# Text rows and layer 0's masks on ScalarE's DMA queue; feed-forward loads after the last weight of layer 0

### What is the reference?

```python
def _L0_attn_ref(data, weight, mask):          # layer 1's is the same, with a bias
    block_mask = mask.reshape(nb, 32, kb, 32).astype(jnp.float32).sum(axis=(1, 3)) > 0
    elem_mask = jnp.repeat(jnp.repeat(block_mask, 32, axis=0), 32, axis=1)
    return jnp.einsum('bsk,nk->bsn', data, weight * elem_mask)   # weight 1024 x 1024

h = _L0_tok_ref(log_dt, Lambda, x, 1024)       # (16, 128, 1024): sum over 64 states of W * exp(dt * Lambda * pos)
h = jnp.concatenate([h, txt], axis=1)          # 77 text rows for each of 16 batches
h = h + _L0_attn_ref(_layernorm(h), L0_attn_weight, L0_attn_mask)
h = h + _L0_ffn_ref(_layernorm(h), ...)        # SwiGLU, 1024 -> 512 -> 1024, tokens and weights as 8-bit integers
h = h + _L1_attn_ref(_layernorm(h), L1_attn_mask, L1_attn_weight, L1_attn_bias)
h = h + _L1_ffn_ref(_layernorm(h), ...)        # 1024 -> 2752 -> 1024, 4-bit codes times absmax, plus rank-16 terms
```

### Which lines change?

ScalarE issues the text rows and layer 0's eight masks before anything else of its program; SyncE no longer issues them, and issues layer 0's weights right behind its small loads. GpSimd waits for the last weight chunk of layer 0 before it issues the feed-forward loads. Nothing else is changed. (`KC` is 8; the long `return` lines are cut.)

```diff
--- before.py
+++ after.py
@@ -395,6 +395,9 @@
             nc.sync.wait_ge(summed, k - KC + 1)
         nc.sync.dma_start(masks[k], io[f"am{k // KC}"][k % KC]).then_inc(mask_loaded[k], 16)
 
+    def load_first_mask(k):
+        nc.scalar.dma_start(masks[k], io["am0"][k]).then_inc(mask_loaded[k], 16)
+
     def load_weight(k):
         if k >= KC:
             nc.sync.wait_ge(summed, k + 1)
@@ -442,7 +445,7 @@
         wv = chunk(KC + k).rearrange("p (g i) -> p g i", i=BW)
         nc.vector.tensor_tensor(wv, wv, on[:, k].unsqueeze(2).to_broadcast([P, NG, BW]), ALU.mult).then_inc(masked_right, 1)
 
-    return dict(load_mask=load_mask, load_weight=load_weight, ...)
+    return dict(load_mask=load_mask, load_first_mask=load_first_mask, w_loaded=w_loaded, load_weight=load_weight, ...)
 
 
@@ -773,9 +776,7 @@
             mix["load"]()
             for dst, src in ((ident32, "ident"), (ones_blocks, "ones_blocks"), (own_group, "own_group"), (offs, "nf4_offs")):
                 nc.sync.dma_start(dst[:], io[src][:]).then_inc(tables, 16)
-            nc.sync.dma_start(hs[:, 0:TXT_TILES], io["txt"].rearrange("(t p) n -> p t n", p=P)).then_inc(txt_loaded, 16)
             for k in range(KC):
-                prep["load_mask"](k)
                 prep["load_weight"](k)
             load_constants(smooth_consts, (ig, "ig"), (iu, "iu"))
             load_constants(inner_consts, (sg, "sg"), (su, "su"), (ii, "ii"))
@@ -1022,6 +1023,9 @@
                     act.wait_ge(turned, turn_order["turn_inter", t - 1] + 1)
                 A(qi[:], xi[:], ACT.Relu, scale=-1.0, bias=qtop[:]).then_inc(qi_ready, 1)
 
+            nc.scalar.dma_start(hs[:, 0:TXT_TILES], io["txt"].rearrange("(t p) n -> p t n", p=P)).then_inc(txt_loaded, 16)
+            for k in range(KC):
+                prep["load_first_mask"](k)
             act.wait_ge(pow_const, 1)
             act.wait_ge(tables, 16 * 4)
             in_places({
@@ -1040,7 +1044,7 @@
             pool.wait_ge(pow_const, 1)
 
             def load_ffn(t, q, i):
-
+                pool.wait_ge(prep["w_loaded"][KC - 1], 16)
                 G.dma_start(wg, io["wg"].rearrange("(k p) n -> p k n", p=P)).then_inc(ffn_loaded, 16)
                 G.dma_start(wu, io["wu"].rearrange("(k p) n -> p k n", p=P)).then_inc(ffn_loaded, 16)
                 G.dma_start(wd[:], io["wd"].rearrange("(k p) n -> p k n", p=P)).then_inc(down_loaded, 16)
```

More of the change, by code:

```diff
@@ L443, in mask_right @@
         nc.vector.tensor_tensor(wv, wv, on[:, k].unsqueeze(2).to_broadcast([P, NG, BW]), ALU.mult).then_inc(masked_right, 1)
-    return dict(load_mask=load_mask, load_weight=load_weight, sum_mask=sum_mask, spread=spread, spread_sum=spread_sum, sum_blocks=sum_blocks, switch=switch,
+    return dict(load_mask=load_mask, load_first_mask=load_first_mask, w_loaded=w_loaded, load_weight=load_weight, sum_mask=sum_mask, spread=spread, spread_sum=spread_sum, sum_blocks=sum_blocks, switch=switch,
                 mask_first=mask_first, mask_off=mask_off, mask_right=mask_right, masked=masked, masked_right=masked_right, summed=summed, on_ready=on_ready)
```

### What did one profiled run look like?

One profiled execution on the slowest core, in us unless ns is written; L12 is line 12 of the kernel. 1 busy time (PEld: TensorE's weight loads), 2 busy tenths in 40 slices (PEclk: granted clock), 3 DMA queues, 4 the chain that ended last, 5 costly groups with the idle time before them and its releaser, 6 DMA issues.

```text
span 471.1 us, 4990 instructions; the slowest of 8 cores (467.2 to 471.1 us)
## 1 busy us (share of the span) xinstructions
PE 408.2 (87%) x1718; PEld 218.1 (46%) x1718; DVE 346.7 (74%) x495; ACT 294.3 (62%) x358; POOL 185.8 (39%) x125
## 2 busy tenths in 40 slices
PE   0202999898589999985999999999999999999996
PEld 0201556443244545452555555555545555555553
DVE  2699945488868798459399999897999999950000
ACT  0499226963643655248499899997998888830000
POOL 3210004469678275202145454455454554541000
PEclk9999999999979999997999999999999999999999
DMA  5999999796400103019974999777787788400000
GB/s 103 300 272 232 221 180 309 258 314 171 158 1 0 46 13 79 0 36 249 207 181 146 257 218 252 180 223 194 210 234 208 217 214 204 123 19 0 18 19 18
DMA packets 25882, 73.97 MB, mean 157 GB/s; under 512 B 4208, under 2 KB 7792, under 8 KB 25856
## 3 DMA queue, kind: packets, MB, share of 16 engines
q1 hardware_dynamic: 23248, 70.50, 54.6%
q0 software_dynamic: 2608, 3.15, 4.9%
HBM read 75.10 MB, written 1.68 MB: 163 GB/s over the span
## 4 chain that ended last, share of the span: by engine, by line
PE 48%; issue 4%; POOL 1%; DMA 1%; DVE 0%; SPq 0%; DVEq 0%; POOLq 0%
PE acc L1497 26%; PE acc L1451 20%; POOL w_attn L363 1%; DMA un_pool<-in_absmax 1%; PE acc L1473 1%; PE acc L1463 0%; PE acc L1480 0%; DVE nf_o L1414 0%; SPq L290 0%; DVEq L1256 0%; POOLq L352 0%
## 5 line engine op out<-in xcount | busy, mean ns | idle before, releaser
L328 ACT ACTIVATE nf_work<-nf_work,offs 128x1024 f32<-128x1024 f32 (+1 forms) x129 | 132.7, 1064 | 9.6 <-DVE nf_work L342 8.3
L342 DVE SCALAR_TENSOR_TENSOR nf_work<-nf_codes,nf_work 128x1024 f32<-128x1024 int32 (+1 forms) x114 | 126.8, 1167 | 5.9 <-ACT nf_work L328 5.8
L1451 PE MATMUL acc<-w_gu,w_attn 128*128 128x410 f32 x240 | 88.4, 525 | 1.0 <-ACT nf_x L1375 0.8
L1451 PEld LDWEIGHTS acc<-w_gu,w_attn 128*128 128x128 f32 x240 | 45.7, 194 | 39.4 <-issue 36.7
L1497 PE MATMUL acc<-nf_x,un_pool 128*128 128x410 f32 x176 | 61.5, 508 | 0.0
L1497 PE MATMUL acc<-nf_x,w_attn 128*128 128x410 f32 x176 | 61.0, 507 | 0.0
L363 POOL TENSOR_TENSOR w_attn<-w_attn,un_pool 128x1024 f32<-128x1024 f32 x16 | 37.7, 2359 | 54.3 <-DVE w_attn L342 54.3
L1193 PE MATMUL ly_pO<-w_attn,ly_xnt 128*128 128x512 f32 x128 | 56.9, 596 | 1.5 <-ACT ly_xnt L988 1.5
L1497 PEld LDWEIGHTS acc<-nf_x,un_pool 128*128 128x128 f32 x176 | 33.2, 189 | 28.0 <-issue 28.0
L1497 PEld LDWEIGHTS acc<-nf_x,w_attn 128*128 128x128 f32 x176 | 33.4, 190 | 27.3 <-issue 27.3
L1051 POOL TENSOR_TENSOR ly_mv<-ly_mv,ly_mhalf 128x1 f32<-128x1 f32 x16 | 11.7, 730 | 80.2 <-DVE ly_mv L830 80.2
(11 more groups left out here) (205 smaller groups left out, 588.0 us busy)
## 6 DMA issues: line engine op xcount, KB each, us to landing
nf_codes<-in_codes SPq DMA_DIRECT2D x30, 512.0 KB, 5.0
un_pool<-in_absmax SPq DMA_DIRECT2D x48, 256.0 KB, 5.7
w_attn<-in_am SPq DMA_DIRECT2D x16, 512.0 KB, 13.9
w_attn<-in_aw SPq DMA_DIRECT2D x16, 512.0 KB, 11.8
nf_absmax<-in_absmax SPq DMA_DIRECT2D x28, 256.0 KB, 5.8
w_attn<-in_codes SPq DMA_DIRECT2D x6, 512.0 KB, 7.1
nf_codes<-in_codes SPq DMA_DIRECT2D x8, 384.0 KB, 4.9
un_pool<-in_absmax SPq DMA_DIRECT2D x10, 192.0 KB, 4.9
```

The lines of the kernel that those rows point to most:

```text
L328: nc.scalar.activation(work[:, 0:n], (codes if i == 0 else work)[:, 0:n], ACT.Prelu, scale=scale, bias=offs[:, i:i + 1], alpha=leak).then_ ...
L342: nc.vector.scalar_tensor_tensor(out=(slots[u % len(slots)] if last else work)[:, 0:n], in0=codes[:, 0:n], scalar=offset, in1=work[:, 0:n] ...
L1451: last = mm(y, w[:, k * P:(k + 1) * P], xt[:, k], start=(k == 0 and (not odd or u == 1)), stop=(k == KC - 1 and odd))
```

### How long did it take before?

| what | before |
|---|---|
| device time, median of 3 runs (lowest, highest) | 496.35 us (470.17, 521.94) |
| the profiled execution: span of the slowest core | 471.1 us |
| spans of the 8 cores in it | 467.2 to 471.1 us |
| busy: TensorE, VectorE, ScalarE, GpSimd | 87%, 74%, 62%, 39% |
| text rows: issued, from issue to landing | 6.20 us, 8.3 us |
| `wg`, `wu`, `wd`: issued by GpSimd | 22.24, 23.33, 24.21 us |
| `wg`, `wu`, `wd`: from issue to landing | 28.4, 43.4, 49.8 us |
| masks of layer 1: the first issued, the last issued | 66.74, 71.2 us |

### Faster or slower?

Change in run time: +1.1%.

The changed kernel is slower: 476.16 us (median of 5 runs, 475.98 to 503.77) against 473.34 us for the kernel before (median of 5, 469.9 to 521.94). The ratio is 1.0111, 95% interval 1.0082 to 1.014. That is about 5 us more, clear of noise and within 2%. (Runs in which one die was granted a lower clock, here those of 496.35 us and above, are left out of every ratio.) The profiled execution spans 474.3 us on its slowest core, before 471.1.

The account below looks back on a forecast made before the run. The front was taken as a ScalarE chain released by one transfer, with TensorE nearly full afterwards. From 470.5 us, 6 for the earlier start and 1 for layer 1's masks gave 463.5, predicted as 464 us, range 456 to 490.

Parts of the forecast that it names:

- The 0.63 given to a change within 2%: Whole kernel: chances were 0.28 faster by over 2%, 0.63 within 2%, 0.09 slower by over 2%.
- The 470.5 us from which the sum started: Whole kernel: starting time of the sum, 470.5 - 6 - 1 = 463.5 us.
- The step that failed: Front, table constants: still behind SyncE's small loads, they should land near 10 us, letting ScalarE start 6 us earlier.
- VectorE's constants: Front, mixer's small loads: perhaps 1 us later; VectorE starts on the text near 9 us, saving 5 to 6 us.
- The large loads: Front, issued from ScalarE's queue at about 0.7 us: text lands near 6 to 7 us, mask 0 near 9.
- The chain from ScalarE to the end: From ScalarE's start onward: ScalarE full, TensorE nearly full, so the 6 us reach the first projection and the end.
- The 1 us of layer 1: ScalarE's 4.41 us wait at 74.19 for layer 1's masks: part goes, counted as 1 us.
- The feed-forward loads: GpSimd's loads: start later but no longer compete with layer 0; layer 1's masks wait for them; no cost in the sum.
- The strongest way to the other side: ScalarE's queue: issuing nine large transfers stalls ScalarE past 20 us, late feed-forward loads hold layer 1; about 482 us.

### Why was the prediction wrong?

The forecast was 464 us, a gain of 1.4%; the changed kernel took 476.16 us, 1.1% more than the kernel before. The direction was wrong, and one link of the argument made it so. That the time still lies inside the stated range of 456 to 490 us is luck: the range reached up for the spread of the timings of the kernel before, not for late small loads. The 0.63 given to a change within 2% was right in size alone, as it was meant for a gain. The 470.5 us from which the sum started stands in no row; the nearest are the lowest time, 470.17, and the span of the profile, 471.1, and half a microsecond changes nothing here.

**Main cause.** ScalarE, whose chain of mask sums, sines and exponentials sets when the first projection can start, does nothing until four small tables (2 to 64 KB) have landed. SyncE issues them behind its other small loads, and in the changed kernel most of the 5 MB of text and masks has been issued from ScalarE's queue by then. The last table, 2 KB, took 14.6 us to land instead of 3.0, and ScalarE started at 21.99 us instead of 16.52. Moving the four table loads ahead of the text, with the rest of the change in place, brought ScalarE's start to 15.63 us and turned the ratio from 1.0111 into 0.9953. Delaying only these loads in the kernel before, so that ScalarE started at 23.09, cost about as much as the whole change did: 476.47 us against 470.03 (one run), and 5.3 us in the median span of four cores over five runs.

**The step that failed** was the time at which the tables land. The prediction put it near 10 us, "still behind SyncE's small loads": it counted their place in their own queue and left out the other queue's traffic. The last of them landed at 21.9. By the same mistake VectorE's constants, small loads on SyncE's queue too, were to come 1 us late; they came 7.6 us late (11.86 against 4.26), and VectorE reached the text at 15.20 instead of the forecast 9. The Trainium skill has the rule, in "DMA: Bandwidth & Descriptors", section "Issuing engines are not separate DMA queues": loads started by different engines run on the same 16 DMA engines and interleave, and starting them on several engines saves only issue time. This trace agrees: the tables' landing went from at most 3.0 us to between 9.7 and 14.6 with a second queue's load beside them.

**The large loads** were put too early as well. The text was to land between 6 and 7 us and landed at 9.5, although the kernel before already showed 8.3 us from its issue to its landing. Mask 0, the first of the eight mask chunks, was to land near 9. In the changed kernel the quickest mask took 10.2 us from issue and was there at 11.4. That alone would still have let ScalarE start about 5 us early, an estimate from 16.52 and 11.4; the tables took it away.

With the tables ahead of the text, mask 0 released ScalarE only at 15.63. Issuing it 3.6 us earlier than in the kernel before, at 3.10 instead of 6.68, brought 0.9 us (0.7 in the median of the cores). So even the repaired change is worth 0.5% and not the 1.4% forecast. A likely reason is that SyncE, free of the tables, issued layer 0's weights from 4.11 on instead of 7.82, so that they shared the DMA engines with the first masks; this was not tested by itself.

**The chain from ScalarE to the end was read rightly.** The first projection followed ScalarE's start by 30.2 to 30.4 us on every core of every variant, with ScalarE starting anywhere from 15.6 to 26.7 us on the slowest cores. (In the kernel before it was so on five cores of eight; on the slowest it took 31.5.) The shift reached the end, less about 1 us: 5.9 us at the first projection (median of the cores), 4.5 at the first feed-forward product, 4.7 in the median span (468.95 and 473.65).

**The 1 us of layer 1** was to come from masks of layer 1 that arrive sooner and shorten ScalarE's wait for them, 4.41 us on the slowest core. The changed kernel cannot show it. The wait is gone there, but so it is when text and masks are held until the tables are there, with layer 1's masks issued as late as before (median of the cores 65.0 us, before 65.5): ScalarE itself comes later. The variant with ScalarE on time, the one with the tables ahead of the text, is the fair test. There these masks went out at 62.3 us in the median, the wait was 2.8 us instead of 4.5, and the first feed-forward product came 1.7 us earlier with the first projection only 0.7 us earlier. That is the forecast 1 us, in the medians of one profile. GpSimd's wait was the smaller part of what made layer 1's masks early in the changed kernel: in the median they went out at 59.4 us, without that wait at 61.8, in the kernel before at 65.5, and with that wait as its only change at 65.3.

**The feed-forward loads** were expected to do no harm, and did none: the wait of GpSimd alone gave a ratio of 1.0020 (0.9992 to 1.0048), the change without it 1.0098, with it 1.0111, intervals that overlap. Held back from 22.24 to 38.42 us, they also landed faster, `wg` in 14.1 us instead of 28.4.

**The strongest way to the other side** was that ScalarE, blocked by issuing nine large loads, would start after 20 us. It had the right engine and the wrong reason. Issuing them kept ScalarE until 7.7 us, far short of the 20 feared; it was the wait for the tables behind them that took until 21.99.

### What carries over to other kernels?

Before bulk loads are moved to the start, look for the small loads that the first instruction of each engine waits for, and give them the head of the queue that goes out first. A second queue gives no second set of DMA engines: every byte issued ahead of a small load, from whichever queue, can delay it. And where an engine's chain is full to the end of a stage, ask which single landing releases it. In the changed kernel 244 GB/s instead of 141 in the first 15 us bought nothing, as the last small table came late.

### What did the runs show of the hardware?

- A load's landing time depends on what both queues have issued, far more than on its size. `nf_offs`, 2 KB, landed in 3.0 us in the kernel before and in 14.6 us beside text and masks; `lam`, 0.5 KB a load, in 2.2 and 8.4. The Trainium skill, "DMA: Bandwidth & Descriptors", section "Anatomy of one DMA — SWDGE (gpsimd) path", gives a fixed cost of about 2 us for a load that GpSimd issues, mostly the receipt of its write. These loads are SyncE's; the 2.2 us of the kernel before are close to that figure, the 8.4 and 14.6 us are not.
- The queue that gets its large loads out well ahead of the other keeps the larger part. With ScalarE's queue first it had 71.5% of the DMA engines' time in the first 20 us and SyncE's, whose weights were issued only from 7.82 on, 13.0%. The masks then took a median of 14.1 us to land and layer 0's weights, on SyncE's queue, 21.4. With SyncE 3.4 us ahead it was 25.8 for the masks and 12.9 for the weights. With the tables first, ScalarE's masks were only 1.0 us ahead of the weights (3.10 against 4.11), and both took about the same: 21.9 and 21.4. Whether this is arbitration between the queues or only the order in which the loads were queued was not tested.
